# A cross-attention stage on eight cores: plain fp32 score and value products, one copy of the probabilities, another order of the query blocks, and a third raw weight buffer

## The edit

Keys, values, queries and probabilities of the cross attention are kept once, as fp32, instead of as `hi` and `lo`; the score product and the value product are then one plain fp32 product each in place of three fp32r ones. The probabilities are copied out of PSUM by VectorE alone. Three query blocks are made before the first scores, and the other five among the first five units; their results go to four PSUM banks instead of two. The output of the value product has its own buffers. A third raw weight buffer is used from the first value panel of the channel mix on, in memory that the remainders leave. The rounding of the feed-forward weights is placed anew among the units: three of its `quantise_up` steps go from VectorE to ScalarE, and two of the late ones come earlier.

```diff
-RAW = 2
+RAW = 3
...
-    kb_hi, at = fixed("xa_kb_hi", [P, PAIRS, 2, KEYS], F32R, kv0)
-    kb_lo, at = fixed("xa_kb_lo", [P, PAIRS, 2, KEYS], F32R, at)
-    vb_hi, at = fixed("xa_vb_hi", [P, PAIRS, 2, P], F32R, at)
-    vb_lo, kv_end = fixed("xa_vb_lo", [P, PAIRS, 2, P], F32R, at)
+    kb, at = fixed("xa_kb", [P, PAIRS, 2, KEYS], F32, kv0)
+    vb, at = fixed("xa_vb", [P, PAIRS, 2, P], F32, at)
+    p0, raw2_at = fixed("xa_p0", [P, GH, OWN], F32, at)
+    raw_at_byte = [raw0, raw0 + PANEL * 4, raw2_at]
+    raw = [fixed(f"raw{i}", [P, KT, D], F32, raw_at_byte[i])[0] for i in range(RAW)]
+    kv_end = raw2_at + PANEL * 4
-    q_hi, at = fixed("xa_q_hi", [P, PAIRS, OWN], F32R, at)
-    q_lo, at = fixed("xa_q_lo", [P, PAIRS, OWN], F32R, at)
+    q, _ = fixed("xa_q", [P, PAIRS, OWN], F32, at)
+    o_hi, at = fixed("xa_o_hi", [P, PAIRS, OWN], F32R, at)
+    o_lo, at = fixed("xa_o_lo", [P, PAIRS, OWN], F32R, at)
...
+    third_from = raw_at[("w", VAL0)]
+    home = [i % 2 if i < third_from else (2, third_from % 2, (third_from + 1) % 2)[(i - third_from) % 3]
+            for i in range(len(stream))]
+    before = [max([j for j in range(i) if home[j] == home[i]], default=-1) for i in range(len(stream))]
+    loads = [home[:i + 1].count(home[i]) for i in range(len(stream))]
...
-    pQ = [bank(2), bank(7)]
+    pQ = [bank(i) for i in (2, 7, 0, 1, 0, 1, 0, 1)]
...
@@ SyncE, load_raw
-                if i >= RAW:
-                    k0, n0 = stream[i - RAW]
+                if before[i] >= 0:
+                    k0, n0 = stream[before[i]]
-                sp.dma_start(raw[i % RAW][:, :, :], src).then_inc(raw_in[i % RAW], 16)
+                sp.dma_start(raw[home[i]][:, :, :], src).then_inc(raw_in[home[i]], 16)
...
@@ ScalarE
-            def kv_high(part):
-                act.wait_ge(kv_zeroed, 2 * part + 2)
+            def kv_take(part):
+                act.wait_ge(kv_zeroed, part + 1)
                 for b in range(2):
                     act.wait_ge(ctx_done, 2 * part + b + 1)
-                    for hi, _, src in context_blocks(part, b, ctx_banks[part][b], kb_hi, kb_lo, vb_hi, vb_lo):
-                        s.activation(hi, src, ACT.Copy).then_inc(kv_hi_done, 1)
+                    for out, src in context_blocks(part, b, ctx_banks[part][b], kb, vb):
+                        s.activation(out, src, ACT.Copy).then_inc(kv_done, 1)
...
-            def q_high(i):
+            kv_take(1)
+            def take_q(i):
                 act.wait_ge(q_done, i + 1)
-                s.activation(q_hi[:, i, :], pQ[i % 2], ACT.Copy, scale=SCALE).then_inc(qhi_done, 1)
+                s.activation(q[:, i, :], pQ[i], ACT.Copy, scale=SCALE).then_inc(q_taken, 1)
...
-            def p_high(u):
-                gq, tt = u // TT, u % TT
-                act.wait_ge(pT_done, u + 1)
-                if u == 0:
-                    act.wait_ge(*panel_used[Q1])
-                if tt == 0:
-                    wait(act, pv_done, 2 * (gq - 1))
-                s.activation(p_hi[gq % 2][:, :, tt * P:(tt + 1) * P], pP[u % 2], ACT.Copy).then_inc(phi_done, 1)
...
-            for i in range(PAIRS):
-                q_high(i)
+            for i in range(QUERIES_AHEAD):
+                take_q(i)
...
-                if 0 <= u - LAG < UNITS:
-                    p_high(u - LAG)
+                if QUERIES_AHEAD + u < PAIRS:
+                    take_q(QUERIES_AHEAD + u)
                 if u in SPLIT and u >= STEPS - 2:
                     o_high(SPLIT[u])
+                if u in FFQ_STEPS and FFQ_EARLY + FFQ_STEPS.index(u) >= FFQ_VECTOR:
+                    raise_late(FFQ_EARLY + FFQ_STEPS.index(u))
...
@@ VectorE
-            def kv_low(part):
-                for b in range(2):
-                    dve.wait_ge(kv_hi_done, 4 * part + 2 * b + 2)
-                    for hi, lo, src in context_blocks(part, b, ctx_banks[part][b], kb_hi, kb_lo, vb_hi, vb_lo):
-                        v.tensor_tensor(lo, src, hi.bitcast(F32), ALU.subtract).then_inc(kv_done, 1)
...
-            def q_low(i):
-                dve.wait_ge(qhi_done, i + 1)
-                v.scalar_tensor_tensor(out=q_lo[:, i, :], in0=pQ[i % 2], scalar=SCALE,
-                                       in1=q_hi[:, i, :].bitcast(F32), op0=ALU.mult,
-                                       op1=ALU.subtract).then_inc(qlo_done, 1)
             def reciprocals(u):
                 dve.wait_ge(exp_done, u + 1)
                 v.reciprocal(sm[:, u % SLOTS, :], sm[:, u % SLOTS, :]).then_inc(recip_done, 1)
-            def p_low(u):
-                cols = slice(u % TT * P, (u % TT + 1) * P)
-                b = u // TT % 2
-                dve.wait_ge(phi_done, u + 1)
-                v.tensor_tensor(p_lo[b][:, :, cols], pP[u % 2], p_hi[b][:, :, cols].bitcast(F32),
-                                ALU.subtract).then_inc(plo_done, 1)
+            def take_p(u):
+                gq, tt = u // TT, u % TT
+                dve.wait_ge(pT_done, u + 1)
+                if tt == 0:
+                    wait(dve, pv_done, 2 * (gq - 1))
+                if u == TT:
+                    dve.wait_ge(q_done, PAIRS)
+                v.tensor_copy(prob[gq % 2][:, :, tt * P:(tt + 1) * P], pP[u % 2]).then_inc(p_taken, 1)
...
             mlink.settle()
-            for i in range(PAIRS):
-                q_low(i)
-                if i == 0:
-                    kv_low(1)
-                if i in FFQ_QUERIES:
-                    quantise_up(FFQ_QUERIES.index(i) + 1)
-                    quantise_clamp(FFQ_QUERIES.index(i) + 1)
+            for f in range(1, FFQ_EARLY):
+                quantise_up(f)
+                quantise_clamp(f)
             maxima(0)
             for u in range(STEPS + 1):
                 if u + 1 < UNITS:
                     maxima(u + 1)
                 if 1 <= u <= UNITS:
                     reciprocals(u - 1)
-                if 0 <= u - LAG - 1 < UNITS:
-                    p_low(u - LAG - 1)
-                if u in FFQ_STEPS:
-                    quantise_up(FFQ_EARLY + FFQ_STEPS.index(u))
+                if 0 <= u - LAG < UNITS:
+                    take_p(u - LAG)
                 if u - 1 in FFQ_STEPS:
                     quantise_clamp(FFQ_EARLY + FFQ_STEPS.index(u - 1))
+                if u in FFQ_STEPS and FFQ_EARLY + FFQ_STEPS.index(u) < FFQ_VECTOR:
+                    quantise_up(FFQ_EARLY + FFQ_STEPS.index(u))
...
@@ TensorE
-                wait(pe, qlo_done, i - 1)
+                if i >= 4:
+                    pe.wait_ge(q_taken, i - 1)
                 cols = slice(i % KT * P, (i % KT + 1) * P)
                 n = 0
                 for k in range(KT):
                     if i == 0:
                         pe.wait_ge(xa_lo_done, k + 1)
                     for w, a in ((wh, xa_hi), (wl, xa_hi), (wh, xa_lo)):
-                        ins = mm(pQ[i % 2], w[:, k, cols], a[:, k, :], start=n == 0, stop=n == 3 * KT - 1)
+                        ins = mm(pQ[i], w[:, k, cols], a[:, k, :], start=n == 0, stop=n == 3 * KT - 1)
                         n += 1
                 ins.then_inc(q_done, 1)
             def scores(u):
                 gq, tt = u // TT, u % TT
                 if tt == 0:
-                    pe.wait_ge(qlo_done, 2 * gq + 2)
+                    pe.wait_ge(q_taken, 2 * gq + 2)
                 if u == 0:
                     pe.wait_ge(kv_done, 8)
...
                 wait(pe, exp_done, u - 3)
                 if u in (2, 3):
-                    pe.wait_ge(qlo_done, PAIRS + u - 3)
+                    pe.wait_ge(q_taken, u - 1)
                 cols = slice(tt * P, (tt + 1) * P)
                 for p in range(2):
                     i = 2 * gq + p
-                    for n, (q, kb) in enumerate(((q_hi, kb_hi), (q_lo, kb_hi), (q_hi, kb_lo))):
-                        ins = mm(pS[u % 4][:, 2 * p:2 * p + 2, :], q[:, i, cols], kb[:, i, :, :],
-                                 start=n == 0, stop=n == 2)
+                    ins = mm(pS[u % 4][:, 2 * p:2 * p + 2, :], q[:, i, cols], kb[:, i, :, :], start=True, stop=True)
                 ins.then_inc(s_done, 1)
             def probabilities(u):
                 pe.wait_ge(prob_done, u + 1)
-                wait(pe, plo_done, u - 1)
+                wait(pe, p_taken, u - 1)
                 for h in range(GH):
                     ins = transpose(pP[u % 2][:, h, :], E[:, u % SLOTS, h, :], ident[:, :])
                 ins.then_inc(pT_done, 1)
             def weighted(i):
                 gq, p = i // 2, i % 2
-                pe.wait_ge(plo_done, TT * (gq + 1))
+                pe.wait_ge(p_taken, TT * (gq + 1))
+                if i < 2:
+                    pe.wait_ge(q_taken, PAIRS)
                 wait(pe, olo_done, i - 1)
-                n = 0
                 for h in range(2):
-                    for vb, pr in ((vb_hi, p_hi), (vb_lo, p_hi), (vb_hi, p_lo)):
-                        ins = mm(pW[p], vb[:, i, h, :], pr[gq % 2][:, 2 * p + h, :], start=n == 0, stop=n == 5)
```

(81 more changed lines are left out.)

9 lines of the change are left out of this document (3 added, 6 removed).

## What the kernel has to compute

```python
def _L0_xattn_ref(x, context, Wq, Wk, Wv, Wo, bo):      # HEADS 16, DIM_HEAD 64, SCALE 64 ** -0.5
    q = (x @ Wq).reshape(B, Nq, HEADS, DIM_HEAD).transpose(0, 2, 1, 3)
    k = (context @ Wk).reshape(B, Nc, HEADS, DIM_HEAD).transpose(0, 2, 1, 3)
    v = (context @ Wv).reshape(B, Nc, HEADS, DIM_HEAD).transpose(0, 2, 1, 3)
    sim = jnp.einsum('bhid,bhjd->bhij', q, k) * SCALE
    attn = jax.nn.softmax(sim, axis=-1)
    out = jnp.einsum('bhij,bhjd->bhid', attn, v)
    return out.transpose(0, 2, 1, 3).reshape(B, Nq, HEADS * DIM_HEAD) @ Wo + bo

def _weight_quant(w):                                    # feed-forward weights, 3 x 512 x 2048
    scale = 1.0 / jnp.clip(jnp.mean(jnp.abs(w)), 1e-05)
    return jnp.clip(jnp.round(w * scale), -1.0, 1.0) / scale

x = x + attn_ref(layernorm(x), ...)                      # time mix, channel mix
x = x + _L0_xattn_ref(layernorm(x), ctx_768, Wq, Wk, Wv, Wo, bo)
x = x + _L0_ffn_ref(layernorm(x), w_gate, w_up, w_down)
```

## Where the time went without the edit

| | before |
|---|---|
| device time, median of 2 (lowest, highest) | 464.69 us (464.31, 465.06) |
| the profiled execution's own time | 461.51 us |
| its span on the slowest core (core 0) | 459.7 us |
| spans of the eight cores | 443.0 to 459.7 us |
| mean granted TensorE clock, core 0 / core 3 | 0.905 / 0.965 |
| busy share on core 0: TensorE, VectorE, ScalarE, GpSimd | 87%, 74%, 56%, 29% |
| chain that ended last, by engine: TensorE, VectorE, ScalarE, GpSimd | 44%, 26%, 13%, 5% |

### Profiler output for the unedited kernel

The page is one execution under the profiler, slowest core; times in us unless marked ns, Lnnn a source line. Parts: engine busy times, 40 slices in busy tenths (PEclk is TensorE's granted clock), DMA queues, the critical chain, the costliest instruction groups (busy, mean ns, idle before and its releaser), DMA issues.

```text
span 459.7 us, 5465 instructions; the slowest of 8 cores (443.0 to 459.7 us)
## 1 busy us (share of the span) xinstructions
PE 400.9 (87%) x1910; PEld 313.7 (68%) x1910; DVE 341.9 (74%) x590; ACT 256.9 (56%) x491; POOL 134.1 (29%) x154
## 2 busy tenths in 40 slices
PE   0499896999969887799999999999994879999996
PEld 0467675889959665578888888857884768754542
DVE  4699897898999995995646355386779885658673
ACT  1859967688634437548524254225259776537551
POOL 2061025130114456710000000046348572442110
PEclk9999997999979998888888888888889789999999
DMA  7882080606003912432554986222552232500001
GB/s 190 237 206 79 1 233 14 182 1 184 2 0 57 303 55 74 131 101 83 185 182 125 291 239 214 95 90 101 172 184 91 92 113 88 168 0 1 23 25 46
DMA packets 26731, 53.52 MB, mean 116 GB/s; under 512 B 1232, under 2 KB 1616, under 8 KB 26704
## 3 DMA queue, kind: packets, MB, share of 16 engines
q1 hardware_dynamic: 26704, 53.18, 38.4%
HBM read 52.12 MB, written 1.05 MB: 116 GB/s over the span
## 4 chain that ended last, share of the span: by engine, by line
PE 44%; DVE 26%; ACT 13%; issue 9%; POOL 5%; DMA 1%; SPq 0%; POOLq 0%; DVEq 0%; ACTq 0%
PE ps L1848 10%; PE ps L1778 6%; PE ps L1905 6%; PE ps L1958 3%; PE ps L1782 3%; PE ps L1823 3%; DVE tm_x_lo L1125 2%; PE ps L1649 2%; ACT tm_mx L775 2%; PE ps L1654 2%; PE ps L1650 2%; DVE tm_ab L1210 2%; ACT tm_hT L768 2%; PE ps L1946 2%; ACT xa_E L978 2%
## 5 line engine op out<-in xcount | busy, mean ns | idle before, releaser
L1649 PE MATMUL ps<-tm_x_hi,w_hi 128*128 128x512 f32 (+2 forms) x192 | 66.2, 360 | 9.5 <-ACT tm_x_hi L795 5.1
L1650 PE MATMUL ps<-tm_x_hi,w_lo 128*128 128x512 f32 (+2 forms) x192 | 64.4, 351 | 0.0
L1108 DVE TENSOR_TENSOR w_lo<-raw,w_hi 128x2048 fp32r<-128x2048 f32 x17 | 39.1, 2299 | 15.5 <-ACT w_hi L739 15.5
L1649 PEld LDWEIGHTS ps<-tm_x_hi,w_hi 128*128 128x128 f32 x192 | 38.4, 200 | 17.4 <-issue 4.7
L1654 PE MATMUL ps<-tm_x_lo,w_hi 128*128 128x512 f32 (+2 forms) x192 | 45.7, 359 | 4.2 <-DVE tm_x_lo L1125 4.1
L739 ACT ACTIVATE w_hi<-raw 128x2048 fp32r<-128x2048 f32 x17 | 32.5, 1917 | 16.2 <-DMA raw<-in_w_value 9.1
L1650 PEld LDWEIGHTS ps<-tm_x_hi,w_lo 128*128 128x128 f32 x192 | 38.3, 200 | 4.2
L1654 PEld LDWEIGHTS ps<-tm_x_lo,w_hi 128*128 128x128 f32 x192 | 33.4, 199 | 10.6 <-DVE tm_x_lo L1125 5.4
L663 POOL TENSOR_TENSOR ln_sc<-ln_mv,eps 128x1 f32<-128x1 f32 (+1 forms) x6 | 2.1, 352 | 112.4 <-DVE ln_mv L1410 112.4
L1778 PE MATMUL ps<-cm_x_hi,w_hi 128*128 128x512 f32 x64 | 28.1, 439 | 4.7 <-DVE cm_rl L1356 3.1
L1118 DVE SCALAR_TENSOR_TENSOR tm_mx<-tm_hT,rest,tm_mx 128x512 f32<-128x512 f32 (+2 forms) x48 | 27.5, 627 | 4.4 <-ACT tm_mx L775 4.4
(11 more groups left out here) (251 smaller groups left out, 1063.4 us busy)
## 6 DMA issues: line engine op xcount, KB each, us to landing
raw<-in_w_gate SPq DMA_DIRECT2D x8, 1024.0 KB, 6.9
raw<-in_w_up SPq DMA_DIRECT2D x8, 1024.0 KB, 6.1
raw<-in_w_down SPq DMA_DIRECT2D x8, 1024.0 KB, 6.6
raw<-in_w_key SPq DMA_DIRECT2D x5, 1024.0 KB, 7.5
raw<-in_w_value SPq DMA_DIRECT2D x5, 1024.0 KB, 5.4
tm_xi<-in_x SPq DMA_DIRECT2D x2, 1024.0 KB, 12.8
raw<-in_w_recept SPq DMA_DIRECT2D x2, 1024.0 KB, 7.4
raw<-in_w_q SPq DMA_DIRECT2D x2, 1024.0 KB, 6.1
```

The source lines that it names most:

```text
L1108: v.tensor_tensor(w_lo[n % RING][:, :, :], raw[i % RAW][:, :, :], w_hi[n % RING][:, :, :].bitcast(F32), ALU.subtract).then_inc(lo_done, 1)
L1649: mm(out[:, 0:N[c]], w_hi[i][:, k, cols], xh[k], start=k == 0, stop=False)
L1650: mm(out[:, 0:N[c]], w_lo[i][:, k, cols], xh[k], start=False, stop=False)
```

## Measured

New time over old: 0.985, so faster.

| | before | after |
|---|---|---|
| device time, median (lowest, highest), all runs | 464.77 us (463.35, 474.4), 10 runs | 456.9 us (455.88, 457.81), 11 runs |
| ratio | | 0.985, 95% interval 0.982 to 0.987 |
| the profiled execution's own time, and span | 461.51, 459.7 us (core 0) | 456.32, 454.2 us (core 5) |
| first query product to first output product, slowest core | 68.9 us | 60.0 us |
| the same on the cores with a clock of 0.955 or more | 64.9 to 69.5 us | 56.1 to 56.2 us |

The kernel became 7.9 us faster, 1.5%: inside 2%, and beyond the noise. The stage from the first query product to the first output product (called the query and unit stage from here on) lost 8.9 us in the two profiles; 2.4 us came back behind it.

What follows compares the result with a forecast made beforehand. TensorE was taken to bound the slowest core where the change acts. Its 10.3 us gap, less 7.6 us of fp32 passes and remaining losses, left nothing; allowing 1 to 2 us gave 463.0 us, 456 to 470 at 8 in 10.

Steps and rivals of the forecast that it cites:

- the place and the filling: Five query blocks, about 16 us, move into the softmax steps and can fill TensorE's gap of 10.3 us there.
- the fp32 passes: Score and value products on TensorE: plain fp32 costs 8.7 us more, 7.6 ahead of the first output products.
- a clock that may rise in places: TensorE's granted clock, taken together with shorter dependence chains: 1 to 2 us allowed as gain.
- the third raw buffer: Brings little on the slowest core, as TensorE is busy all of 200 to 300 us; no size given.
- The rival: Output products run at 0.81, some 5 us, plus 4 us of new gaps: about 474 us; slower by over 2% 0.05.

## Looking back

### Why the prediction was right in direction and short in size

It forecast 463.0 us, 456 to 470, within 2%; the kernel took 456.9 us against 464.8 us, 1.5% faster. The gain was 7.9 us where some 2 us had been forecast. The range held by 0.9 us; three terms were wrong in the same direction, so that it held at all is in part luck.

"The stage" is the stretch from the first query product to the first output product; "at the higher clock" means cores with a mean granted clock of 0.955 or more.

- **Right: the place and the filling.** The prediction said that five query blocks move into TensorE's gap of 10.3 us among the softmax units, and that VectorE and ScalarE, with some 45 us of work each, are close enough to their limits to leave 2 to 3 us of gap. On the slowest core of the two profiles TensorE's idle time in the stage fell from 10.3 to 2.2 us, with the two others busy 41 and 42 us. That the filling also needed the new placement of the rounding it did not say.
- **The step that failed: the fp32 passes were priced at 8.7 us, 7.6 of them against that gap.** The prediction took a plain fp32 product of 512 columns at the pace of a stretch with a granted clock of 0.81 (1.08 us), three fp32r ones at 0.80 us, and half of each for 256 columns. With three fp32r passes in place of four fp32 ones the changed kernel took 453.96 us, 2.9 us less: that is the net price of the fourth pass, 3 us where 8.7 had been set. Two things were off. A unit's six fp32r score products took 0.80 to 0.89 us at full clock in the old kernel, not the 0.68 us that half the pace of its 512-column output products (0.227 us) gives, so the two plain ones at 0.87 us cost 0.07 us more at most, where 0.28 us had been set; only the value products cost 0.33 us for each pair of heads, where 0.54 us had been set. And the clock in the later units is 1.00.
- **Left out: the half clock behind the gap.** On the slowest core of the old kernel TensorE was busy half the time from 345 to 355 us, and was then granted 0.50 (1.2 GHz) from 355 to 360 us. The six pairs of value products of its stage took 10.6 us, and would have taken 6 x 1.39 = 8.3 us at full clock. The clock fell so on all eight cores of the old kernel and on none of the changed one. The prediction allowed for "a clock that may rise in places", together with shorter chains, with 1 to 2 us in all.
- **Wrong: the third raw buffer "brings little".** With two buffers the changed kernel took 461.02 us, 4.1 us more (6 us more on the cores at the higher clock, 443.2 against 437.0 us). The prediction looked for it in the channel mix, where TensorE is indeed busy throughout on the slowest core; the buffer acts behind it, where VectorE's rounding steps otherwise wait 8.1 us for their panels among the softmax units, in place of 0.9 us.
- **The rival, a denser TensorE at 0.81 in the output products, did not come** in the profiles of the two kernels, where they ran at 1.00. It is no empty one: in the profiles of four altered kernels two or four cores ran them, and all behind them, at 0.81.

**The main cause** is the last of three steps: the query blocks and the rounding steps moved among the units while the probabilities are copied once. It fills TensorE's gaps and takes its idle time in the stage from 10.3 to 2.2 us. The changed kernel was taken apart from the old side; first the cores at the higher clock:

- the plain fp32 storage and products with the third buffer, order, copies and rounding as they were: 445.4 to 442.1 us. The two were not separated from the old side.
- the single copy of the probabilities on top of that: 442.0 us, nothing.
- the new order and the new rounding on top of both: 437.0 us.

In device times the same steps are 464.8, 460.8, 461.7 and 456.9 us, with a wide scatter in the middle two. On the cores with their channel mix at 0.81, one of which ends last in both profiles, nearly all of the gain in the stage comes with the last step: 68.9 and 66.6 us in the old kernel, 66.8 us before the last step, 60.0 and 59.9 us in the changed kernel.

The last step and the single copy need each other. With ScalarE's copies put back the changed kernel took 463.59 us, 6.7 us more (446.0 us at the higher clock, more than the 442.1 us of the old order with both copies). In the changed kernel TensorE's query blocks fill the early units and ScalarE the later ones (busy 27.07 of 27.1 us). It is the rounding that matters here, not the place of the query blocks: with all query blocks ahead and the new rounding kept, the second copy still cost 6.3 us (470.7 against 464.37 us), and with the old rounding nothing. With the old rounding VectorE is the fullest of the engines behind TensorE (50 us busy of 63) and TensorE's gaps end on its copy, so time taken from ScalarE is not felt; this reading of the busy times was not tested by itself.

Still open: the two profiled executions differ by 5.2 us and the medians by 7.9. The profiled one of the old kernel (461.5 us) is faster than all its other runs in the result. Its stage took 64.9 to 69.5 us on the cores at the higher clock, against 56.1 to 56.2 us in the changed kernel; the granted clock of the stage was 0.97 on the core with 64.9 us and 0.93 on that with 69.5 us, and TensorE was idle 11.5 and 13.3 us there, so the falling clock is part of the spread, but how much of the gain it is was not measured. With the old order and both copies, but plain fp32 products and the third buffer, TensorE was idle 8.0 us in the stage on the cores at the higher clock and the clock did not fall among the units on any core; what sets the fall off is thus open too. The order was not undone with the rounding held right for both, so their 4.8 us are not divided. And 2.4 us came back behind the stage: 0.7 us of it is the last four value products (3.43 us in place of 2.72). With the three rounding steps of ScalarE back on VectorE the part behind the stage took 79.4 us in place of 81.0, so about 1.6 us come with their new place.

### What to carry to other kernels

Price a product of another precision by the distance between starts of the very shape in its own surroundings, transpositions and short runs included, and not by scaling the pace of a long run of wide products. In a pipeline of four engines find who sets the pace in each part before a saving is counted: the same copies of ScalarE were worth nothing with the rounding steps at their old places on VectorE, and 6.3 to 6.7 us with the new places and three of them on ScalarE. A gap of TensorE can cost twice, once by itself and once by the clock that falls behind it (six pairs of value products took 10.6 us in place of 8.3), so work that fills the gap can be worth more than its own length.

### What the runs showed of the hardware that was not expected

The granted clock of 0.81 took pairs of cores, not a die: in the old kernel's profile cores 0 and 1 had 0.905 and 0.910 on average, cores 2 and 3 of the same die 0.981 and 0.965; in the new one cores 4 and 5 had 0.915, cores 6 and 7 0.975 and 0.967. It lasted through the channel mix (118.6 and 120.4 us long in place of 104 to 108) and ended at about 341 us on the slowest core of the new kernel (0.81 from 335 to 340 us, 0.96 from 340 to 345 us, 1.00 from 345 to 350 us), with TensorE busy 5.00 of 5.00 us in each of these stretches. In other executions it came later: with all early rounding on VectorE, cores 6 and 7 had a channel mix of 106.2 and 105.0 us, and 90.7 us behind the stage, at 0.81, in place of 79.4. 0.81 lies between TensorE's two levels of 1.2 and 2.4 GHz. The Trainium skill, on the page "TensorE: Matmul & The Clock Gate", section "Seeing it yourself", names a current limit of 13/16 of the clock (0.81) that takes a whole die while the dense load lasts. The size agrees with the trace; that it takes the whole die and stays does not, and here the measurement decides.
